# One decoder layer on one core: the chunks of packed feed-forward weights leave the value and first-product stages, and two of three attention steps take one

## The chip, the cores and the metric

The kernel runs on one core of a Trainium2 chip. The metric is the device time of one execution in microseconds (us); the median of three runs of the kernel before is 1728.56 us.

## What is computed

Input is 8 sequences of 256 tokens with 512 features. The layer is attention with 32 query heads, 8 key heads of size 128 and a sliding window of 64, a layer norm, a gated feed-forward with 1792 hidden features, and a second layer norm. Everything is float32. The feed-forward weights come as 4-bit codes with one scale per 64 weights:

```python
x = _layernorm(x + attn(x, wq, wk, wv, wo))
Wg = dequant_nf4(gate_q, gate_absmax, (M, HD))   # code table[q] * absmax per block of 64
Wu = dequant_nf4(up_q, up_absmax, (M, HD))
Wd = dequant_nf4(down_q, down_absmax, (HD, M))
h = jax.nn.silu(x @ Wg.T) * (x @ Wu.T)
x = _layernorm(x + h @ Wd.T)
```

## The kernel before

Each float32 factor is split in a high and a low part, and a product is three matmul passes (`PASSES`). TensorE (PE) is fed through PSUM, ScalarE (ACT) makes high parts, VectorE (DVE) and GpSimd (POOL) make low parts, and SyncE (SP) issues every DMA. Each engine works through a fixed list in program order; semaphores join them.

**Values.** `values(j)` for 16 token tiles, 24 matmuls each (384 in all, L639). ACT and DVE take each result (`take_v`) to a stage that SP stores to memory.

**Products.** Queries and keys come from a seven-product block scheme: a round `r` has slots 0 to 6, each 6 matmuls (L659), 40 rounds, 280 products. Two PSUM banks are shared, so ACT copies (`keep`, slots 0, 2, 4 and the copy after slot 5) and DVE sums (`combine`, after slots 1, 5 and 6, in the first 32 products after 4 in place of 5) must follow each other. Slot 3 waits for the sum after slot 1, slot 6 for the sum after slot 5. The first 32 products (`AHEAD`) run alone; the others are woven into the attention steps at places 0 to 4, four or five in a step.

**Steps.** There are 64 steps `n`, one per key-head group and sequence; steps 0 to 56 hold products. A busy step on PE is: `scores(n, 1)`, place 0, output projection of step n-2 (first half), place 1, its second half, `context(n-1)`, place 2, `scores(n+1, 0)`, place 3, `turn_probs(n)`, place 4. `turn_probs(n)` writes the banks that held the context of n-1, so it waits until DVE has made the low part of that (`split_context`, o_parts), and until POOL has normalised both halves of the probabilities. DVE in a step: `split_probs(n-1)`, `softmax_max(n, 1)`, `invert_sum(n, 0)`, place 0, `add_y(n-2, 0)`, place 1, `invert_sum(n, 1)`, `add_y(n-2, 1)`, `split_context(n-1)`, place 2, `softmax_max(n+1, 0)`, place 3, [chunk], place 4. POOL ends a step with the work of place 4, with a low part of an output weight where n mod 4 is 0, and with [chunk].

**Chunks.** The codes are unpacked in 84 chunks of 256 columns and parked in memory for the feed-forward. For one chunk SP loads codes (`load_codes`) and scales (`load_absmax`), ACT packs the codes to bytes (`pack`, L825) and makes 8 rows of pair values (`pair_values`, L911), DVE makes four bit planes (`take_bits`, L1140) and merges in three steps (`merge`, L1154), POOL scales and splits (`scale`, three instructions), and SP stores the result (`park`). Chunks below `MID` use one buffer of each kind: `pair_values(f)` waits until POOL has scaled chunk f-1, and `mid_chunk(f)` on SP is park(f-1), absmax(f), codes(f+1), in this order. The pair buffer also holds second-half activations in the switch steps 23 to 25 (`load_xs`).

Seven chunks lie in the value stage (`V_CHUNK`), four in the first products (`R_CHUNK`), 27 in the even steps from 2 to 56 but the switch (`MID_STEPS`), 46 in the feed-forward.

**Feed-forward.** 28 steps of 16.3 us on PE: 48 matmuls of gate and up (L795), then 24 of down for the step before (L814). The chunks go two or three to a step (`ffn_chunks`); `load_ffn` brings the next weight group at steps 1, 5, 9 and so on.

Of the kernel before, what the change touches and what calls it, by code (L numbers as in the profile page):

```python
# [59 lines left out]
SLOTS = 7  # L60
# [16 lines left out]
STEPS = G * B  # L77
# [32 lines left out]
SWITCH_STEPS = [n_ for n_, i_ in PLACED if SLOTS * SWITCH - 1 <= PLACED[n_, i_] <= SLOTS * (SWITCH + 1)]  # L110
V_CHUNK = {j_: f_ for f_, j_ in enumerate((3, 5, 7, 9, 11, 13, 15))}
R_CHUNK = {p_: len(V_CHUNK) + f_ for f_, p_ in enumerate((4, 11, 18, 25))}
FIRST_CHUNKS = len(V_CHUNK) + len(R_CHUNK)
MID_STEPS = [n_ for n_ in range(2, STEPS) if busy(n_) and n_ % 2 == 0 and not min(SWITCH_STEPS) <= n_ <= max(SWITCH_STEPS) + 1]
MID_CHUNK = {n_: FIRST_CHUNKS + f_ for f_, n_ in enumerate(MID_STEPS)}
MID = FIRST_CHUNKS + len(MID_STEPS)
LATE_STEPS = 22
# [13 lines left out]
def decoder_layer(nc, x, xT, w_units, w_v, w_o, codes, absmax, masks, identity, out):  # L131
    ctx = ExitStack()
    with ctx:
# [206 lines left out]
        def _(sp):  # L340
# [84 lines left out]
            def load_xs(slot):  # L425
                if slot >= 2:
                    sp.wait_ge(xc_lo, 2 * SLOTS + slot - 1)
                if slot == 0:

                    sp.wait_ge(w_split_ready, FIRST_CHUNKS + sum(n < min(SWITCH_STEPS) for n in MID_STEPS))  # L430
# [99 lines left out]
            for j in range(TT):  # L530
# [15 lines left out]
                store_v(2 * j)  # L546
                if j in V_CHUNK:
                    mid_chunk(V_CHUNK[j])
            store_v(2 * TT - 1)


            for p in range(AHEAD):
# [5 lines left out]
                after(p)  # L558
                if p in R_CHUNK:
                    mid_chunk(R_CHUNK[p])  # L560
                if p == 15:
# [12 lines left out]
            for n in range(STEPS):  # L574
# [3 lines left out]
                for place in PLACES:  # L578
                    if place == 1:
                        if n in MID_STEPS:  # L580
                            mid_chunk(MID_CHUNK[n])
                        elif n == MID_STEPS[-1] + 1:
                            park(MID - 1)
                    if place == 2 and n + 1 < STEPS:
                        load_v(n + 1)
                    if (n, place) in PLACED:
                        after(PLACED[n, place])
# [235 lines left out]
        def _(act):  # L823
# [74 lines left out]

            def pair_values(f, first, end):

                ck = Chunk(f)
                if first == 0:
                    act.wait_ge(bits_ready, f + 1)
                    if ck.before("pair"):
                        act.wait_ge(w_split_ready, f - ck.before("pair") + 1)
                    if FIRST_CHUNKS <= f < MID and MID_STEPS[f - FIRST_CHUNKS] > max(SWITCH_STEPS):

                        act.wait_ge(xc_lo, 3 * SLOTS)
                for k in range(first, end):
# [3 lines left out]
                if end == 8:  # L913
                    pair.then_inc(pairs_ready, 1)

# [57 lines left out]
            for j in range(TT):  # L973
                if j + 2 < TT:
                    split_xv(j + 2)
                if j == 2:
                    pack(0)
                take_v(2 * j)
# [6 lines left out]
                if j in V_CHUNK:  # L985
                    pair_values(V_CHUNK[j], 0, 8)
                    pack(V_CHUNK[j] + 1)
                take_v(2 * j + 1)
            for p in range(AHEAD):
                after(p)  # L990
                if p in (12, 13, 22, 23):
                    split_wo(0, (12, 13, 22, 23).index(p))
                if p in R_CHUNK:
                    pair_values(R_CHUNK[p], 0, 4)
                if p - 1 in R_CHUNK:
                    pair_values(R_CHUNK[p - 1], 4, 8)
                    pack(R_CHUNK[p - 1] + 1)
                if p == SLOTS * rounds_of(0) + 6:
                    split_qk(0)
            split_qk(1)  # L1000
            for n in range(STEPS + 2):
# [42 lines left out]
            def ffn(s):  # L1044
                chunks = list(ffn_chunks(s)) if s < FFN_STEPS else []
                if s < FFN_STEPS:
                    for c in range(2):
# [7 lines left out]
                        for f in chunks[c:c + 1]:  # L1055
                            pair_values(f, 0, 8)
                            if f + 1 < CHUNKS:
                                pack(f + 1)
# [6 lines left out]
                    for f in chunks[2:]:  # L1065
                        pair_values(f, 0, 8)
                        if f + 1 < CHUNKS:
                            pack(f + 1)
# [12 lines left out]
        def _(dve):  # L1081
# [157 lines left out]
            for j in range(TT):  # L1239
                if j + 2 < TT:  # L1240
                    split_xv(j + 2)
                if j == 2:
                    take_bits(0)
                take_v(2 * j)
# [6 lines left out]
                take_v(2 * j + 1)  # L1251
                if j - 1 in V_CHUNK:
                    merge(V_CHUNK[j - 1])
                    take_bits(V_CHUNK[j - 1] + 1)
            merge(V_CHUNK[TT - 1])
            take_bits(V_CHUNK[TT - 1] + 1)
            for p in range(AHEAD):
                after(p)
                if p - 3 in R_CHUNK:
                    merge(R_CHUNK[p - 3])  # L1260
                    take_bits(R_CHUNK[p - 3] + 1)
                if p == AHEAD - 2:
                    softmax_max(0, 0)
            for n in range(STEPS + 2):
# [120 lines left out]
        def _(pool):  # L1385
# [90 lines left out]
            for j in range(TT):  # L1476
# [8 lines left out]
                if j - 1 in V_CHUNK:  # L1485
                    scale(V_CHUNK[j - 1])
            scale(V_CHUNK[TT - 1])
            for p in range(AHEAD):
                after(p)
                if p in (12, 13, 22, 23):  # L1490
                    split_wo(0, (12, 13, 22, 23).index(p))
                if p - 3 in R_CHUNK:
                    scale(R_CHUNK[p - 3])
                if p == SLOTS * rounds_of(0) + 6:
# [89 lines left out]
```

## Time and profile before

| what | value |
|---|---|
| median of 3 runs | 1728.56 us (1726.89 to 1731.11) |
| the profiled execution's own time | 1730.29 us |
| its span | 1728.2 us |
| PE busy | 1600.1 us, 93% |
| DVE busy | 1209.0 us, 70% |
| ACT busy | 999.6 us, 58% |
| POOL busy | 1032.2 us, 60% |

The span is cut here in the value stage (to 111.5 us), the first products (to 213), the steps with products (to 1151), the last steps (to 1245) and the feed-forward. Busy shares are of one engine; an engine's idle time matters where PE waits for it.

### The profile page before, as it was taken

The page shows a single profiled execution, that of the slowest core. Times are in us where ns is not written, and L with a number is a line of the kernel's source. Part 1 is how long each engine was busy: PE and PEld are TensorE (multiplying, and loading weights), DVE is VectorE, ACT ScalarE, POOL GpSimd, SP SyncE. Part 2 cuts the span into 40 slices and gives each one's busy share as a digit, 9 for nine tenths or more (in the row PEclk, how much of TensorE's full clock was granted, in tenths as well). Part 3 has the DMA queues.
Part 4 walks back from the last instruction along what each step waited for, and adds up shares of the span by engine and source line. Part 5 has one row for each costly group of instructions (what it writes and reads, how often), then busy time and mean ns, then how long its engine had stood idle before and what let it go on. Part 6 is the DMA issues. An engine that isn't in the chain of part 4 may idle for free.

```text
span 1728.2 us, 25826 instructions
## 1 busy us (share of the span) xinstructions
PE 1600.1 (93%) x7792; PEld 1335.4 (77%) x7792; DVE 1209.0 (70%) x2731; ACT 999.6 (58%) x2952; POOL 1032.2 (60%) x1038
## 2 busy tenths in 40 slices
PE   8855799999999999999999999999999998999997
PEld 6644578788788778788788788788788886888885
DVE  6545478688778778787787877867767667577535
ACT  5534477676676676676676666656455444454312
POOL 2335677677777677777776776846035545454414
PEclk9988799999999999999999999999999999999998
DMA  8784454454554655565545545536132342323302
GB/s 283 246 292 156 144 186 150 144 167 145 165 160 141 197 174 151 155 220 191 156 140 172 164 138 161 160 116 220 52 117 82 122 138 70 131 76 136 113 1 97
DMA packets 169561, 260.51 MB, mean 151 GB/s; under 512 B 15056, under 2 KB 131920, under 8 KB 169424
## 3 DMA queue, kind: packets, MB, share of 16 engines
q1 hardware_dynamic: 169424, 258.86, 46.8%
q8 instruction: 64, 1.05, 0.2%
q14 instruction: 73, 0.60, 0.1%
HBM read 169.67 MB, written 89.13 MB: 150 GB/s over the span
## 4 chain that ended last, share of the span: by engine, by line
PE 71%; DVE 12%; DMA 5%; ACT 4%; issue 4%; POOL 2%; SPq 2%; DVEq 0%; ACTq 0%; POOLq 0%
PE ps L659 19%; PE ps L719 17%; PE ps L795 15%; PE ps L814 8%; PE ps L707 4%; DVE pair_value_mid L1154 3%; PE ps L674 3%; PE ps L694 2%; DVE probs L1169 2%; DMA code_sb_mid<-codes 1%; DMA qk_raw<-qk_scr 1%; PE ps L639 1%; DMA code_sb_late<-codes 1%; PE ps L676 1%; DVE c_sb L1086 1%
## 5 line engine op out<-in xcount | busy, mean ns | idle before, releaser
L659 PE MATMUL ps<-xc,wc 128*128 128x512 f32 x1680 | 458.3, 411 | 81.7 <-DVE c_sb L1086 56.0
L659 PEld LDWEIGHTS ps<-xc,wc 128*128 128x128 f32 x1680 | 307.8, 195 | 149.4 <-issue 67.4
L719 PE MATMUL ps<-wo_parts,o_parts 128*128 128x512 f32 x1536 | 370.5, 394 | 0.0
L719 PEld LDWEIGHTS ps<-wo_parts,o_parts 128*128 128x128 f32 x1536 | 291.6, 191 | 62.0
L795 PE MATMUL ps<-x_parts,ffn_w 128*128 128x512 f32 x1344 | 309.6, 389 | 0.0
L795 PEld LDWEIGHTS ps<-x_parts,ffn_w 128*128 128x128 f32 x1344 | 252.1, 188 | 52.3
L1387 POOL TENSOR_TENSOR hid<-hid_f,hid 128x512 fp32r<-128x512 f32 x56 | 101.5, 1831 | 270.6 <-ACT hid L825 270.6
L938 ACT ACTIVATE probs<-probs,neg_max 128x128 f32<-128x128 f32 x512 | 198.9, 397 | 101.8 <-DVE neg_max L1174 101.8
L1387 POOL TENSOR_TENSOR probs<-probs,row_inv 128x512 f32<-128x512 f32 x128 | 135.6, 1060 | 165.2 <-DVE row_inv L1180 164.2
L1086 DVE TENSOR_TENSOR acc<-ps,acc 128x512 f32<-128x512 f32 x240 | 158.7, 683 | 72.1 <-PE ps L719 63.8
L1387 POOL TENSOR_TENSOR q_parts<-qk_raw,q_parts 128x512 fp32r<-128x512 f32 x128 | 173.1, 1373 | 0.0
L814 PE MATMUL ps<-ffn_w,hid 128*128 128x512 f32 x672 | 158.5, 392 | 7.3 <-DVE acc L1086 7.3
L1154 DVE COPY_PREDICATED pair_value_late<-code_bits_late,pair_value_late 128x1024 f32<-128x1024 uint8 x138 | 156.8, 1136 | 7.9 <-ACT pair_value_late L911 4.8
L814 PEld LDWEIGHTS ps<-ffn_w,hid 128*128 128x128 f32 x672 | 127.0, 189 | 34.9 <-issue 7.3
L911 ACT ACTIVATE pair_value_late<-code_bits_late 128x256 f32<-128x256 uint8 x368 | 117.5, 405 | 49.1 <-POOL w_split_late L1387 46.6
L1154 DVE COPY_PREDICATED pair_value_mid<-code_bits_mid,pair_value_mid 128x1024 f32<-128x1024 uint8 (+2 forms) x114 | 134.3, 1178 | 2.6
L674 PE MATMUL ps<-k_parts,q_parts 128*128 128x256 f32 x512 | 126.5, 325 | 1.9 <-DVE row_max L1169 1.9
L1387 POOL TENSOR_TENSOR wc<-w_raw,wc 128x256 fp32r<-128x256 f32 x120 | 98.2, 821 | 46.8 <-ACT wc L825 46.6
L1051 ACT ACTIVATE silu_g<-ps 128x512 f32<-128x512 f32 x56 | 33.2, 594 | 159.6 <-PE ps L795 159.6
L1169 DVE CUSTOM_DVE_ANT_0 probs<-ps,probs 128x128 f32<-128x128 f32 x512 | 118.3, 287 | 4.4
L825 ACT ACTIVATE wc<-w_raw 128x256 fp32r<-128x256 f32 x200 | 81.9, 412 | 60.0 <-PE ps L659 58.7
L1086 DVE TENSOR_TENSOR c_sb<-ps,s_sb 128x512 f32<-128x512 f32 x120 | 81.9, 683 | 47.9 <-PE ps L659 30.5
(81 smaller groups left out, 2758.7 us busy)
## 6 DMA issues: line engine op xcount, KB each, us to landing
qk_scr<-c_sb SPq DMA_DIRECT2D x160, 256.0 KB, 3.0
qk_raw<-qk_scr SPq DMA_DIRECT2D x64, 640.0 KB, 4.8
v_parts<-v_scr SPq DMA_DIRECT2D x192, 128.0 KB, 2.6
ffn_w<-ffn_parts SPq DMA_DIRECT2D x21, 1024.0 KB, 8.6
w_raw<-w_units SPq DMA_DIRECT2D x40, 512.0 KB, 4.8
v_scr<-v_stage SPq DMA_DIRECT2D x32, 512.0 KB, 4.3
wo_raw<-w_o SPq DMA_DIRECT2D x32, 512.0 KB, 4.6
ffn_parts<-w_split_late SPq DMA_DIRECT2D x46, 256.0 KB, 2.8
```

Of the source, the lines that this page charges most:

```text
L659: mm = nc.tensor.matmul(to, wc[:, slot, s, k, :], xc[:, slot, m, k, :], start=(slot in (0, 1, 3) and k == 0 and n == 0), stop=(k == 1 and ...
L674: nc.tensor.matmul(score[:, j, :, :], q_parts[n % 2][:, HI, c, j, :], k_parts[n % 2][:, :, ws:ws + P], start=True, stop=False)
L719: mm = nc.tensor.matmul(Y[tt], o_parts[:, s, h, tt * P:(tt + 1) * P], wo_parts[:, (HQ * gq + h) % WO_RING, m, :], start=(h == 0 and k == 0 ...
L795: mm = nc.tensor.matmul(GU[2 * c + kind], w[:, st_, i, col:col + P], xp[tb // 2][:, mv, k, (tb % 2) * 512:(tb % 2) * 512 + 512], start=(k ...
L814: mm = nc.tensor.matmul(DOWN[tt], hid[(s - 1) % 2][:, st_, c, tt * P:(tt + 1) * P], w[:, mv, 4 + c, :], start=(c == 0 and n == 0), stop=(c ...
L825: return nc.scalar.activation(dst, src, ACT.Copy)
L911: pair = nc.scalar.activation(ck.buffer("pair")[:, k, :], ck.buffer("bits")[:, 0, :], ACT.Copy, bias=base, scale=slope)
L938: e = nc.scalar.activation(at_, at_, ACT.Exp, bias=neg_max[:, c, j:j + 1], scale=SCALE, accum_out=row_sum[:, c, j:j + 1])
L1086: return nc.vector.tensor_tensor(dst, a, b, ALU.add)
L1154: nc.vector.copy_predicated(view[:, :, 0, :], ck.buffer("bits")[:, level:level + 1, :].broadcast_to([P, 8 >> level, CW]), view[:, :, 1 << ...
L1169: m = nc.vector.tensor_tensor_reduce(out=tile, in0=score[:, j, 0, :], in1=tile, scale=1.0, scalar=-3.4e38, op0=ALU.add, op1=ALU.max, accum ...
L1387: return nc.gpsimd.tensor_tensor(dst, a, b, op)
```

## The change

No chunk lies beside values and first products any more (`V_CHUNK` and `R_CHUNK` are gone; codes 0 are packed after product 14 and their bits taken after product 16). Of the steps 2 to 56 those with n mod 3 = 2 or 0 take a chunk, the switch left out, and step 56: 35 in all. The other 49 go to the feed-forward, with three chunks in steps 4, 8, 13, 17 and 21 (before: 10 and 21). In a chunk step ACT makes its eight pair rows in one run after place 0 and packs the next codes right behind it, both ahead of `exps(n, 1)`; DVE merges after place 1, ahead of `invert_sum(n, 1)`, and not after place 3; SP issues `mid_chunk` ahead of the transfers of place 0, not of place 1. POOL's `scale` stays at the end of the step.

```diff
-V_CHUNK = {j_: f_ for f_, j_ in enumerate((3, 5, 7, 9, 11, 13, 15))}
-R_CHUNK = {p_: len(V_CHUNK) + f_ for f_, p_ in enumerate((4, 11, 18, 25))}
-MID_STEPS = [n_ for n_ in range(2, STEPS) if busy(n_) and n_ % 2 == 0 and not min(SWITCH_STEPS) <= n_ <= max(SWITCH_STEPS) + 1]
+MID_STEPS = [n_ for n_ in range(2, STEPS) if busy(n_) and n_ % 3 != 1 and not min(SWITCH_STEPS) <= n_ <= max(SWITCH_STEPS) + 1]
...
                 for place in PLACES:
-                    if place == 1:
+                    if place == 0:
                         if n in MID_STEPS:
                             mid_chunk(MID_CHUNK[n])
...
-                if j in V_CHUNK:
-                    pair_values(V_CHUNK[j], 0, 8)
-                    pack(V_CHUNK[j] + 1)
...
                 placed(0)
                 if n in MID_STEPS:
-                    pair_values(MID_CHUNK[n], 0, 4)
+                    pair_values(MID_CHUNK[n])
+                    if MID_CHUNK[n] + 1 < MID:
+                        pack(MID_CHUNK[n] + 1)
                 if n < STEPS:
                     exps(n, 1)
                 placed(1)
-                if n in MID_STEPS:
-                    pair_values(MID_CHUNK[n], 4, 8)
...
-                if n in MID_STEPS[:-1]:
-                    pack(MID_CHUNK[n] + 1)
...
                 placed(1)
+                if n in MID_STEPS:
+                    f = MID_CHUNK[n]
+                    merge(f)
+                    if f + 1 < MID:
+                        take_bits(f + 1)
                 if n < STEPS:
                     invert_sum(n, 1)
...
                     placed(3)
-                    if n in MID_STEPS:
-                        f = MID_CHUNK[n]
-                        merge(f)
-                        if f + 1 < MID:
-                            take_bits(f + 1)
                     placed(4)
```

## Rows read from the trace of the kernel before

**Rows 1.** Busy time by stage: stretch, its length, then each engine.

```profile
core 0: us, PE busy (x) PEld busy (x) DVE busy (x) ACT busy (x) POOL busy (x), PEclk, DMA share, GB/s
0.00:111.50 111.50, 94.33 (x384) 75.24 (x385) 63.15 (x94) 56.49 (x127) 40.52 (x43) 0.97 0.81 271
...
234.80:1150.60 915.80, 879.27 (x4576) 745.55 (x4576) 705.47 (x1862) 625.16 (x1941) 658.54 (x675) 0.99 0.52 161
```

**Rows 2.** Timeline of PE, values and first products: start, length, what.

```profile
12.43 46.83 PE L639 MATMUL ps<-wv,xv 128*128 128x512 f32 x204 [0.43 <-DVE wv L1083]
...
111.53 2.88 PE L659 MATMUL ps<-xc,wc 128*128 128x512 f32 x12
133.97 2.90 PE L659 MATMUL ps<-xc,wc 128*128 128x512 f32 x6 [19.56 <-ACT s_sb L825]
...
142.98 7.08 PE L659 MATMUL ps<-xc,wc 128*128 128x512 f32 x30 [0.78 <-ACT s_sb L825]
```

**Rows 3.** DMA issues up to 225 us: count, KB each, median us to landing.

```profile
x_raw<-xT SPq DMA_DIRECT2D x4, 1024.0 KB, 6.9
...
acc<-x SPq DMA_DIRECT2D x4, 512.0 KB, 11.6
```

**Rows 4.** Timeline of PE, starts of steps 37 to 39 (the L674 rows).

```profile
818.95 0.28 PE L674 MATMUL ps<-k_parts,q_parts 128*128 128x256 f32 x1
...
835.39 0.28 PE L674 MATMUL ps<-k_parts,q_parts 128*128 128x256 f32 x1
...
848.25 1.03 PE L694 MATMUL ps<-ident,probs 128*128 128x128 f32 x8
...
850.65 0.28 PE L674 MATMUL ps<-k_parts,q_parts 128*128 128x256 f32 x1
...
854.75 2.90 PE L659 MATMUL ps<-xc,wc 128*128 128x512 f32 x6 [3.06 <-DVE c_sb L1086]
```

**Rows 5.** Timeline of ACT and DVE in step 38.

```profile
840.22 1.32 ACT L911 ACTIVATE pair_value_mid<-code_bits_mid 128x256 f32<-128x256 uint8 x4
...
843.11 0.18 DVE L1180 RECIPROCAL row_inv<-row_sum 128x4 f32<-128x4 f32 x1 [1.53 <-ACT probs L938]
...
844.82 1.29 DVE L1083 TENSOR_TENSOR o_parts<-ps,o_parts 128x512 fp32r<-128x512 f32 x2 [0.76 <-ACT o_parts L825]
...
849.25 3.91 DVE L1154 COPY_PREDICATED pair_value_mid<-code_bits_mid,pair_value_mid 128x1024 f32<-128x1024 uint8 x3
```

**Rows 6.** End of POOL's scale of steps 38 and 48, and PE's start of step 49.

```profile
855.36 0.73 POOL L1387 TENSOR_TENSOR w_split_mid<-pair_value_mid,w_split_mid 128x256 fp32r<-128x256 f32 x1
...
1027.55 0.74 POOL L1387 TENSOR_TENSOR w_split_mid<-pair_value_mid,w_split_mid 128x256 fp32r<-128x256 f32 x1
...
1019.56 0.28 PE L674 MATMUL ps<-k_parts,q_parts 128*128 128x256 f32 x1
```

**Rows 7.** SP's issues of one `mid_chunk`, and the landing of all codes from 213 to 1150 us.

```profile
839.22 0.57 SPq L396 DMA_DIRECT2D ffn_parts<-w_split_mid  x1
...
841.33 0.58 SPq L383 DMA_DIRECT2D code_sb_mid<-codes  x1
...
DMA to landing us min/median/max: 2.6/3.7/5.4
```

**Rows 8.** Three merges with POOL idle, three beside POOL's hidden low parts, all bit planes.

```profile
121.65 2.52 DVE L1154 COPY_PREDICATED pair_value_mid<-code_bits_mid,pair_value_mid 128x1024 f32<-128x1024 uint8 x3
...
1406.19 4.47 DVE L1154 COPY_PREDICATED pair_value_late<-code_bits_late,pair_value_late 128x1024 f32<-128x1024 uint8 x3
...
L1140 DVE TENSOR_TENSOR code_bits_mid<-code_u_mid,bit_of 128x256 int32<-128x256 int32 x38 | 34.3, 903 | 3.9
```

**Rows 9.** The one long stall of the feed-forward, ACT and PE.

```profile
1427.62 0.42 ACT L825 ACTIVATE code_u_late<-code_sb_late 128x256 uint8<-128x256 uint8 x1 [5.79 <-DMA code_sb_late<-codes]
...
1441.57 7.21 PE L814 MATMUL ps<-ffn_w,hid 128*128 128x512 f32 x24 [6.50 <-DVE acc L1086]
```

More of the change, by code:

```diff
@@ L110 @@
 SWITCH_STEPS = [n_ for n_, i_ in PLACED if SLOTS * SWITCH - 1 <= PLACED[n_, i_] <= SLOTS * (SWITCH + 1)]
-V_CHUNK = {j_: f_ for f_, j_ in enumerate((3, 5, 7, 9, 11, 13, 15))}
-R_CHUNK = {p_: len(V_CHUNK) + f_ for f_, p_ in enumerate((4, 11, 18, 25))}
-FIRST_CHUNKS = len(V_CHUNK) + len(R_CHUNK)
-MID_STEPS = [n_ for n_ in range(2, STEPS) if busy(n_) and n_ % 2 == 0 and not min(SWITCH_STEPS) <= n_ <= max(SWITCH_STEPS) + 1]
-MID_CHUNK = {n_: FIRST_CHUNKS + f_ for f_, n_ in enumerate(MID_STEPS)}
-MID = FIRST_CHUNKS + len(MID_STEPS)
+MID_STEPS = [n_ for n_ in range(2, STEPS) if busy(n_) and n_ % 3 != 1 and not min(SWITCH_STEPS) <= n_ <= max(SWITCH_STEPS) + 1]
+MID_CHUNK = {n_: f_ for f_, n_ in enumerate(MID_STEPS)}
+MID = len(MID_STEPS)
 LATE_STEPS = 22
@@ L428, in load_xs @@
                 if slot == 0:
-                    sp.wait_ge(w_split_ready, FIRST_CHUNKS + sum(n < min(SWITCH_STEPS) for n in MID_STEPS))
+                    sp.wait_ge(w_split_ready, sum(n < min(SWITCH_STEPS) for n in MID_STEPS))
                 what = X_SECOND[slot]
@@ L546, in _ @@
                 store_v(2 * j)
-                if j in V_CHUNK:
-                    mid_chunk(V_CHUNK[j])
             store_v(2 * TT - 1)
@@ L558, in _ @@
                 after(p)
-                if p in R_CHUNK:
-                    mid_chunk(R_CHUNK[p])
                 if p == 15:
@@ L897, in pack, with pair_values @@
                 copy(ck.buffer("u8")[:, :], low_bytes).then_inc(packed, 1)
-            def pair_values(f, first, end):
+            def pair_values(f):
                 ck = Chunk(f)
[L902 to L909, printed above, removed]
+                act.wait_ge(bits_ready, f + 1)
+                if ck.before("pair"):
+                    act.wait_ge(w_split_ready, f - ck.before("pair") + 1)
+                if f < MID and MID_STEPS[f] > max(SWITCH_STEPS):
+                    act.wait_ge(xc_lo, 3 * SLOTS)
+                for k in range(8):
                     base, slope = code_lines()[k]
@@ L912, in pair_values @@
                                                 bias=base, scale=slope)
-                if end == 8:
-                    pair.then_inc(pairs_ready, 1)
+                pair.then_inc(pairs_ready, 1)
             def split_qk(n):
@@ L975, in _ @@
                     split_xv(j + 2)
-                if j == 2:
-                    pack(0)
                 take_v(2 * j)
@@ L984, in _ @@
                         split_w(0, slot)
-                if j in V_CHUNK:
-                    pair_values(V_CHUNK[j], 0, 8)
-                    pack(V_CHUNK[j] + 1)
                 take_v(2 * j + 1)
@@ L992, in _ @@
                     split_wo(0, (12, 13, 22, 23).index(p))
[L993 to L997, printed above, removed]
+                if p == 14:
+                    pack(0)
                 if p == SLOTS * rounds_of(0) + 6:
@@ L1055, in ffn @@
                         for f in chunks[c:c + 1]:
-                            pair_values(f, 0, 8)
+                            pair_values(f)
                             if f + 1 < CHUNKS:
@@ L1065, in ffn @@
                     for f in chunks[2:]:
-                        pair_values(f, 0, 8)
+                        pair_values(f)
                         if f + 1 < CHUNKS:
@@ L1241, in _ @@
                     split_xv(j + 2)
-                if j == 2:
-                    take_bits(0)
                 take_v(2 * j)
@@ L1251, in _ @@
                 take_v(2 * j + 1)
[L1252 to L1256, printed above, removed]
             for p in range(AHEAD):
                 after(p)
-                if p - 3 in R_CHUNK:
-                    merge(R_CHUNK[p - 3])
-                    take_bits(R_CHUNK[p - 3] + 1)
+                if p == 16:
+                    take_bits(0)
                 if p == AHEAD - 2:
@@ L1484, in _ @@
                             split_w(0, slot)
-                if j - 1 in V_CHUNK:
-                    scale(V_CHUNK[j - 1])
-            scale(V_CHUNK[TT - 1])
             for p in range(AHEAD):
@@ L1491, in _ @@
                     split_wo(0, (12, 13, 22, 23).index(p))
-                if p - 3 in R_CHUNK:
-                    scale(R_CHUNK[p - 3])
                 if p == SLOTS * rounds_of(0) + 6:
```

## Prediction

> **What bounds the kernel now.** I read the busy time by stage first, then PE's timeline in each stage for its gaps, and then, for each gap, the timelines of the engines it waited for. PE sets the end nearly everywhere; what differs is how often it is kept waiting.
>
> In the value stage PE is busy 94.3 of 111.5 us [rows 1]. Where nothing stops it, 204 matmuls take 46.83 us, 0.2296 each [rows 2]. Then, after the first two products, PE waits 19.56 us for ACT, whose list still holds takes of values and chunk work [rows 2]. In the first products PE needs 7.08 us for five and then has one gap of 0.78 us in a round [rows 2]; yet from 133.97 to the start of step 0 at about 212.7 it needs 79 us for 30 products, because each of the four chunks there puts its merges ahead of a sum that PE waits for.
>
> In the steps PE is busy 879 of 915.8 us for steps 2 to 56 [rows 1]. A step of four products takes 15.26 us and one of five 16.44 when nothing stops PE (steps 38 and 37, [rows 4]). The main loss is in every step with n mod 8 = 7: slot 5 sits at place 4 of the even step before, its sum on DVE stands behind the merges of 3.91 us [rows 5], and the product of slot 6 waits 3.06 us and then runs its 6 matmuls in 2.90 us, not 1.62 [rows 4]. The same gap comes seven times. Idle time of PE is 36.5 us [rows 1]; the slowed matmuls behind the gaps add, by my estimate, about half as much again, so steps 2 to 56 lose some 56 us.
>
> In the feed-forward PE loses 8.3 us once: step 10 has three chunks and its codes land late, behind the weights of the next group; ACT waits 5.79 us for them, and PE then waits 6.50 us for DVE and starts slowly [rows 9].
>
> **The head: -60 us.** Eleven chunks go; DVE's merges there (2.52 us for three, [rows 8]), the bit planes, ACT's 8 pair rows and their waits for codes with them. Values: 12 matmuls are done by 12.43 us; the other 372 at 0.2296 us end at 97.8 (now 111.5). The next wait in line is ACT's first `keep`, which needs the stored sums of the last x block. Tile 12 comes at about 76 us; 6.9 us for the block to land [rows 3], about 5 for four POOL sums, 3 to issue, some 5 to store: 96 at the least. The accumulator loads share the queues in that stretch (11.6 us to land, [rows 3]) and could make it 108. The DMA share is 0.81 now [rows 1] and less data (3 of 30 MB) goes in less time, so I take 103 for the third product, not 96. Then 30 products at 1.39 us (five in 7.08, [rows 2]), a gap of 0.78 in each of 4.3 rounds and one `scores`: 46 us, step 0 at 149. ACT then reaches the split of the second query block before it has landed, which the chunk work hid: its load waits for the first split on POOL; 3.5 us. So 212.7 - 149 - 3.5 = 60. Bounds: 50 and 67.
>
> **The feed-forward: -6 us.** Three chunks more. The three-chunk steps are now 4, 8, 13, 17 and 21, none just behind a weight load, so the 8.3 us go. Step 21 has three chunks already and its period is 0.2 us over the others; I charge 0.3 for each new one and 1 us for steps 14 and 18, where a late load meets a late ACT. Bounds: -8 and +8 (one such stall as today's stays and one is new).
>
> **The steps: +39 us.** The gap of the n mod 8 = 7 steps goes, as the merges no longer stand between places 3 and 4. Of the 56 us only the short gaps of the other phases stay, 6 us. What comes instead is read from step 38, which starts at 835.39 and is followed at 850.65 [rows 4]. I write times from a step's start.
>
> First of a pair (18 steps; 56 and the first of each pair). ACT starts the pair rows at 4.8 [rows 5]; eight instead of four take 2.6 us (twice 1.32). Merges start at 7.5. POOL has nothing to do there, as its next work waits for `invert_sum(n, 1)` behind the merges, so I take 2.52 us for the merges [rows 8] and 0.5 for the bits: 10.6. From the row-sum inverse to the end of o_parts DVE needs 2.0 us of work (0.18, 0.69, 1.29, overlapped; [rows 5]): 12.6. `turn_probs` starts now at 848.25 - 835.39 = 12.9. So most of these steps just fit. Where SP is late (n mod 4 = 1, its queue held by `load_wo` until POOL's last work of the step before) the codes land late for `pack`, and where slots 5 and 6 sit at places 2 and 3 or 3 and 4 the sum is late: I take 0.7 us as mean, 13 us in all. Lower bound 0, upper 2.0, if the merges take today's 3.91.
>
> Second of a pair (17 steps). Here the single buffers bite. POOL ends the scale of the chunk before at 5.4 us into the next step for step 38 (856.09 - 850.65) and at 8.7 for step 48 (1028.29 - 1019.56) [rows 4, 6]. Call it E. `pair_values` waits for it; so does SP's park, and codes follow park by 2.1 us [rows 7] and land 3.7 us later: E + 5.8. `pack` 0.4, then `exps(n, 1)` 1.6, held back behind both: E + 7.9; inverse, sum, o_parts: E + 10.1. The queue behind it: on ACT the context copies, on SP the stores of place 0 and the next values, which have over 10 us to spare. `turn_probs` is due at 12.9, so PE loses E - 2.8. E should be a little less than today, as POOL is no longer slowed by merges beside it but starts its later work later: I take 5.4, and 0.3 more on the mean for the slots 5 and 6: 2.9 us, 49 in all. Bounds: E 4.4 and 7.4, so 1.9 and 4.9.
>
> Sum 13 + 49 + 6 = 68 us of gaps, times 1.4 for the slow matmuls behind them (3.06 cost 4.3 or more in rows 4; short gaps cost less): 95, against 56 now: +39. The eight added chunks cost nothing but this: DVE, 705 us busy [rows 1], gets 8 times 4.4 us in 916. The switch steps may gain 1 us; left out.
>
> **Sum.** 1730.3 - 60 - 6 + 39 = 1703.3, against the profiled execution's own time, which lies 1.7 us over the median. For the median: 1702.
>
> **A rule on the merges.** Three merges take 2.52 us with POOL idle and 4.47 beside its work, bit planes 903 ns on the mean [rows 8]. The Trainium skill, SBUF — State Buffer, section "Who interferes with whom", says that a DVE instruction with two SBUF inputs and a GpSimd instruction that reads SBUF exclude each other. By that rule the moved merges are quick only if POOL is really idle then; if not, it is the rival C.
>
> **Rivals.** A, the other side: POOL ends as late as it does today, E = 7 (between 5.4 and 8.7, [rows 6]), since `normalize(n, 1)` and all that follows now wait for the merges. Then each second of a pair loses 4.5, not 2.9: 17 x 1.6 x 1.4 = 38 us, 1740. It decides from E = 6.6 on, where the gain is gone. For it: POOL's busy 659 of 916 us and its late end in step 48. Against it: in step 38 it has idle time before its query splits. 0.23.
>
> B, the chain at E is hidden more than I think (codes at the lower landing time of 2.6, E at 4.4): 2.1 us less, 17 x 2.1 x 1.4 = 50, 1652 to 1675. 0.14.
>
> C, merges of 3.91 and bits of 0.9 as now: 18 x 1.3 x 1.4 = 33 us, less where a step has five products: 1726. 0.10.
>
> D, the head is held by transfers (third product at 111 or later, rounds as now slowed by stores): 20 us less gain, 1722. 0.09.
>
> E, gains and losses cancel by other small waits: 0.04.
>
> **How the numbers follow.** A measurement of this kernel tells 0.3%, 5.2 us, from no change. My case has 0.40 and spans 1685 to 1720: all faster. A: slower 0.20, same 0.03. B: faster 0.14. C: faster 0.04, same 0.04, slower 0.02. D: faster 0.04, same 0.03, slower 0.02. E: 0.02 same, 0.02 slower. Faster 0.62, same 0.12, slower 0.26. The range leaves out one in ten on each side: 1668 to 1745; of my case alone 1685 to 1720.
>
> **What the profile after would show.** Third product near 103 us and step 0 near 149. No gap of 3 us in steps with n mod 8 = 7 unless it is the second of a pair. In second steps ACT waits for POOL's w_split_mid and for codes ahead of L825, and PE's gap stands ahead of L694 (or of a product behind it), 2 to 4 us, none in the first steps. Three merges in the steps at 2.5 us. No feed-forward period over 18 us. The forecast is wrong if steps 2 to 56 take more than 975 us (now 915.8) or less than 935, or if step 0 starts after 160.

## The result, and the profile after

The changed kernel takes 1720.6 us (median of 6 runs, 1714.1 to 1723.5) against 1729.5 (6 runs, 1726.9 to 1733.5) before. The ratio is 0.9938, 95% interval 0.9914 to 0.9962: 0.6% faster, where 1.5% was forecast (1702 against 1728.56). Its profiled run took 1714.2 us, the low end of its runs; the one before took 1730.3, 0.8 over its median. So the profiles differ by 16 us and the medians by 9.

Busy time by stage, after (columns as in [rows 1]): values, first products to the start of step 0, steps 2 to 56, the last steps, the feed-forward.

```profile
0.00:97.10 97.10, 89.57 (x384) 73.15 (x385) 46.59 (x76) 42.40 (x76) 30.44 (x31) 1.00 0.91 314
97.10:154.20 57.10, 48.39 (x202) 37.35 (x200) 21.70 (x42) 26.77 (x60) 34.49 (x41) 0.97 0.63 205
176.20:1137.20 961.00, 888.93 (x4576) 750.18 (x4575) 691.86 (x1897) 647.21 (x2013) 641.29 (x699) 0.98 0.51 158
1137.20:1228.00 90.80, 84.43 (x484) 71.89 (x483) 69.36 (x225) 54.40 (x176) 42.75 (x40) 1.00 0.44 144
1228.00:1712.20 484.20, 463.44 (x2049) 381.11 (x2047) 311.38 (x439) 214.29 (x573) 223.22 (x209) 0.99 0.30 102
```

The start of step 2 came 58.6 us earlier (176.2, was 234.8). Steps 2 to 56 took 45.2 more (961.0, was 915.8 in [rows 1]), the last steps 3.9 less (94.7 before), the feed-forward 1.3 more (482.9 before). Together that is -16.0.

PE in the head, after (start, length, what, [idle before]):

```profile
97.13 2.88 PE L652 MATMUL ps<-xc,wc 128*128 128x512 f32 x12
102.43 5.96 PE L652 MATMUL ps<-xc,wc 128*128 128x512 f32 x18 [2.42 <-ACT s_sb L818]
109.16 10.00 PE L652 MATMUL ps<-xc,wc 128*128 128x512 f32 x42 [0.78 <-ACT s_sb L818]
```

The third product starts at 102.4, not 133.97, and 2.42 us stand where 19.56 stood [rows 2]; after it short gaps of 0.55 to 0.78 us follow, and no four long ones.

In the steps the loss is not where it was. What PE waited for from 177 to 1080 us, after (us in total, times, longest):

```profile
PE ps L687 <- DVE o_parts L1064: 33.7, 13, 6.3
PE ps L652 <- DVE c_sb L1067: 16.6, 16, 4.7
```

Before, from 213 to 1150 us, `turn_probs` (L694, now L687) waited 1.1 us in all and the products 35.0 for DVE's sums. And ACT, then SP, after, from 177 to 1135 us:

```profile
ACT code_u_mid L818 <- DMA code_sb_mid<-codes: 81.5, 29, 6.5
...
ACT pair_value_mid L903 <- POOL w_split_mid L1360: 13.7, 8, 2.7
...
SPq L393 <- POOL w_split_mid L1360: 50.2, 16, 4.5
```

The costliest wait of ACT is for codes: 29 of 34 packs stand in it. ACT's own wait for POOL's scale, with which the predicted chain begins, is a sixth of that; SP's wait for the same scale, ahead of `park` and so of the codes, is 50.2 us. Of the 81.5 us of ACT, 41.1 lie in the 17 second steps of a pair and 40.4 in first steps, where no scale is waited for. Step 33, the worst (starts at 712.2), shows how it runs: SP, ACT, DVE, PE.

```profile
716.44 0.35 SPq L479 DMA_DIRECT2D wo_raw<-w_o  x1
...
717.82 1.40 SPq L463 DMA_DIRECT2D qk_raw<-qk_scr  x1
...
721.39 0.60 SPq L380 DMA_DIRECT2D code_sb_mid<-codes  x1
...
718.70 2.56 ACT L903 ACTIVATE pair_value_mid<-code_bits_mid 128x256 f32<-128x256 uint8 x8 [2.08 <-issue]
727.34 0.42 ACT L818 ACTIVATE code_u_mid<-code_sb_mid 128x256 uint8<-128x256 uint8 x1 [6.08 <-DMA code_sb_mid<-codes]
...
721.29 2.60 DVE L1135 COPY_PREDICATED pair_value_mid<-code_bits_mid,pair_value_mid 128x1024 f32<-128x1024 uint8 x3 [0.79 <-ACT pair_value_mid L903]
727.78 0.42 DVE L1121 TENSOR_TENSOR code_bits_mid<-code_u_mid,bit_of 128x256 int32<-128x256 int32 x1 [3.90 <-ACT code_u_mid L818]
...
731.43 1.94 PE L687 MATMUL ps<-ident,probs 128*128 128x128 f32 x8 [6.27 <-DVE o_parts L1064]
```

The merges end at 723.9, in good time. SP comes late, since `load_wo` waited for POOL until 716.4; codes issued at 721.4 land at 727.3, and behind `pack` stand `exps(n, 1)`, then the context copies, then PE. Step 35 is the first of a pair and loses 3.94 us behind a pack that waits 5.6 us for codes; steps 17 and 41, first ones too, lose 4.49 and 4.26.

The feed-forward has no 8.3-us stall any more [rows 9], but from step 3 to 22 ten periods lie between 16.6 and 18.4 us instead of 16.3 (steps are counted from 0; the first and the last of the ten were long before too). Four of the others, steps 5, 9, 14 and 18, come right behind a new three-chunk step and are 6.0 us too long together. In the other four, steps 7, 11, 15 and 19, ACT waited 5.7 to 8.4 us for codes issued behind a weight group; they are 3.2 us too long. Step 5 of PE, with the third chunk of step 4: ACT, DVE and PE:

```profile
1315.13 2.56 ACT L903 ACTIVATE pair_value_late<-code_bits_late 128x256 f32<-128x256 uint8 x8 [6.08 <-POOL w_split_late L1360]
...
1318.03 0.42 DVE L1121 TENSOR_TENSOR code_bits_late<-code_u_late,bit_of 128x256 int32<-128x256 int32 x1 [5.08 <-ACT code_u_late L818]
1318.37 2.60 DVE L1135 COPY_PREDICATED pair_value_late<-code_bits_late,pair_value_late 128x1024 f32<-128x1024 uint8 x3
1320.86 2.48 DVE L1067 TENSOR_TENSOR acc<-ps,acc 128x512 f32<-128x512 f32 x4
...
1321.69 5.72 PE L807 MATMUL ps<-ffn_w,hid 128*128 128x512 f32 x24 [1.82 <-DVE acc L1067]
```

No code is late here. The feed-forward has two pair buffers, and the third chunk's pair rows wait 6.08 us until POOL has scaled one free; merges and additions on DVE, then PE, come behind them.

### The profile page after: what moved, and what is told of

It is laid out like the page before. It is cut to its first block, busy times and chain, and to the rows that moved or that the text cites. A ratio compares the mean times of both kernels' runs of the same rounds, so it can differ in the third digit from the quotient of the medians.

```text
span 1712.2 us, 25826 instructions
## 1 busy us (share of the span) xinstructions
PE 1595.2 (93%) x7792; PEld 1330.7 (78%) x7792; DVE 1154.9 (67%) x2731; ACT 1001.9 (59%) x2952; POOL 989.9 (58%) x1038
## 4 chain that ended last, share of the span: by engine, by line
PE 42%; POOL 15%; DMA 11%; DVE 10%; ACT 10%; issue 7%; SPq 4%; DVEq 0%; ACTq 0%; POOLq 0%
PE ps L652 11%; PE ps L788 8%; PE ps L712 8%; DMA code_sb_mid<-codes 5%; PE ps L807 4%; PE ps L632 4%; POOL q_parts L1360 3%; DMA code_sb_late<-codes 3%; ACT pair_value_late L903 3%; ACT probs L929 2%; PE ps L700 2%; SPq L387 2%; PE ps L687 2%; POOL wo_parts L1360 2%; POOL hid L1360 2%
## 5 line engine op out<-in xcount | busy, mean ns | idle before, releaser
L712 PE MATMUL ps<-wo_parts,o_parts 128*128 128x512 f32 x1536 | 365.6, 391 | 0.0
L712 PEld LDWEIGHTS ps<-wo_parts,o_parts 128*128 128x128 f32 x1536 | 287.3, 188 | 59.9
L903 ACT ACTIVATE pair_value_late<-code_bits_late 128x256 f32<-128x256 uint8 x392 | 125.5, 404 | 89.8 <-POOL w_split_late L1360 79.7
L1135 DVE COPY_PREDICATED pair_value_late<-code_bits_late,pair_value_late 128x1024 f32<-128x1024 uint8 x147 | 165.1, 1123 | 8.1 <-ACT pair_value_late L903 4.8
L1360 POOL TENSOR_TENSOR q_parts<-qk_raw,q_parts 128x512 fp32r<-128x512 f32 x128 | 168.2, 1335 | 0.0
L669 PE MATMUL ps<-k_parts,q_parts 128*128 128x128 f32 x512 | 114.6, 224 | 0.0
L1360 POOL TENSOR_TENSOR wc<-w_raw,wc 128x256 fp32r<-128x256 f32 x120 | 89.6, 748 | 42.2 <-ACT wc L818 41.5
L1135 DVE COPY_PREDICATED pair_value_mid<-code_bits_mid,pair_value_mid 128x1024 f32<-128x1024 uint8 (+2 forms) x105 | 92.2, 878 | 31.4 <-ACT pair_value_mid L903 29.0
L667 PEld LDWEIGHTS ps<-k_parts,q_parts 128*128 128x128 f32 x512 | 98.2, 192 | 17.4 <-issue 6.1
```

The lines of the kernel that those rows point to most:

```text
L667: nc.tensor.matmul(score[:, j, :, :], q_parts[n % 2][:, HI, c, j, :], k_parts[n % 2][:, :, ws:ws + P], start=True, stop=False)
L669: mm = nc.tensor.matmul(score[:, j, 0, :], q_parts[n % 2][:, LO, c, j, :], k_parts[n % 2][:, HI, ws:ws + P], start=False, stop=True)
L712: mm = nc.tensor.matmul(Y[tt], o_parts[:, s, h, tt * P:(tt + 1) * P], wo_parts[:, (HQ * gq + h) % WO_RING, m, :], start=(h == 0 and k == 0 ...
L1135: nc.vector.copy_predicated(view[:, :, 0, :], ck.buffer("bits")[:, level:level + 1, :].broadcast_to([P, 8 >> level, CW]), view[:, :, 1 << ...
L1360: return nc.gpsimd.tensor_tensor(dst, a, b, op)
```

## Experiments

Each ratio is to the kernel before, timed beside the variant, with its 95% interval. "Changed kernel" is the one of the diff ahead of the prediction. Stage lengths from the profiled run of each, in us; "to feed-forward" is from the end of step 56 to the feed-forward, and the last column is the median time of the runs:

| kernel | step 0 at | steps 2 to 56 | to feed-forward | feed-forward | time |
|---|---|---|---|---|---|
| before | 212.7 | 915.8 | 94.7 | 482.9 | 1729.5 |
| changed | 154.2 | 961.0 | 90.8 | 484.2 | 1720.6 |
| e2 scale early | 153.8 | 968.4 | 92.3 | 484.3 | 1724.1 |
| e3 pack and bits late | 155.2 | 903.0 | 90.3 | 486.0 | 1656.7 |
| e4 merges late | 154.7 | 1016.4 | 99.7 | 486.6 | 1776.6 |
| e5 additions first | 152.9 | 964.0 | 90.0 | 483.5 | 1724.5 |
| e6 bits late | 155.0 | 967.5 | 92.0 | 485.4 | 1724.9 |
| e7 = e3 + e5 | 155.1 | 901.1 | 92.7 | 486.9 | 1659.2 |
| e8 = e3, 39 chunks | 157.4 | 911.3 | 93.4 | 475.1 | 1659.9 |
| e9 = e3 + e2 | 152.6 | 887.4 | 94.9 | 485.7 | 1644.5 |
| e10 = e3, 38 chunks | 154.0 | 908.4 | 90.9 | 483.4 | 1658.8 |
| e11 codes first | 153.5 | 940.2 | 90.7 | 484.6 | 1691.3 |
| e12 = e9, 39 chunks | 155.1 | 890.5 | 93.7 | 474.5 | 1635.7 |
| e13 = e11 + e2 | 155.2 | 936.2 | 91.1 | 483.6 | 1695.0 |

### e1: the changed kernel again

> The changed kernel again, nothing edited. Its six timed runs so far lie in two groups, 1714.1 and 1720.4 to 1723.5 us, and the profiled one was of the lower group. Theory 1 (the upper group is the usual one and loses its 6 us in one place): some profile shows a stretch that is longer by about 6 us. Theory 2 (small differences everywhere): the stages all differ by parts of a us. Expected ratio to the kernel before 0.994, time 1714 to 1724 us.

1721.3 us (1716.2 to 1726.6, 7 runs), ratio 0.9951 (0.9932 to 0.9970). The runs spread over 10 us again, some near 1716 and most above 1720; the profile of one at 1716.2 is like the one shown. What sets the spread stays open. Each profile is of a single run, so differences of 2 or 3 us in the table above are not read. The changed kernel's own profile is of a run 6 us under its median, that of e13 is 6 under, those of e4 and e11 are 7 and 4 over theirs.

### e2: POOL scales the chunk earlier

```diff
                 normalize(n, 1)
+                if n in MID_STEPS:
+                    scale(MID_CHUNK[n])
                 placed(1)
```
(and not behind place 4)

> One edit to the changed kernel: GpSimd scales a chunk right behind normalize(n, 1), not at the end of the step; nothing is left out. Theory (what my prediction said of the second step of a pair: its pair rows and its codes wait for the scale of the chunk before, which ends 4 to 8.7 us into the step): the scale then ends at 14 to 15 us of its own step, before the next one starts, the waits of ScalarE for w_split_mid go, and steps 2 to 56 fall from 961 us by 20 to 30 us, the whole to about 1690 to 1698 us. Rival (the order on VectorE alone, merges ahead of the row-sum inverse, makes the gaps): ScalarE's wait goes and the gaps of TensorE stay; under 8 us gained. Rival 2 (GpSimd's later work, 2.3 us later in each chunk step, delays the next query parts): slower than the changed kernel.

1724.1, ratio 0.9966 (0.9954 to 0.9978): no gain, so the theory fails. The wait for the scale is gone from ACT's waits, and the wait for codes has grown:

```profile
ACT code_u_mid L818 <- DMA code_sb_mid<-codes: 102.1, 27, 9.2
```

The scale's 2.2 us now stand in front of POOL's splits of queries and keys, and `load_qk`, ahead of `mid_chunk` on SP, waits for those (SP waited 151 us for them in the changed kernel and 207 here, 177 to 1135 us). The scale now ends 2.1 us before a second step begins, not 5.7 us into it (means of 17), and yet the codes land 10.8 us into the step, as they did. So E alone is not what PE pays for.

### e3: pack and bit planes back behind place 3

```diff
                     pair_values(MID_CHUNK[n])
-                    if MID_CHUNK[n] + 1 < MID:
-                        pack(MID_CHUNK[n] + 1)
...
                 placed(3)
+                if n in MID_STEPS[:-1]:
+                    pack(MID_CHUNK[n] + 1)
```
(`take_bits` on DVE moves likewise; pair rows and merges stay early)

> One edit to the changed kernel: the next chunk's codes are packed (ScalarE) and its bits taken (VectorE) after place 3, as in the kernel before, and not ahead of exps(n, 1) and invert_sum(n, 1); pair rows and merges stay early. Theory 1 (the landing of the codes, scale end + 5.8 us, sets the second step of a pair): gaps of 4 us shrink by the 2.8 us between E + 10.1 and E + 7.3, 13 such steps, 25 to 40 us less, 1680 to 1697 us. Theory 2 (the pair rows' own wait for the scale sets it and the codes come on top only where the step before had load_wo): 8 to 15 us less, 1705 to 1712 us.

1656.7 us (1654.6 to 1658.7), ratio 0.9575 (0.9556 to 0.9594), better than the 1680 to 1697 of theory 1. Steps 2 to 56 fall from 961.0 to 903.0, below the 915.8 of the kernel before, with eight chunks more than there. ACT waits for no codes at all, and PE's waits (177 to 1080 us) are

```profile
PE ps L652 <- DVE c_sb L1067: 19.4, 18, 3.3
PE ps L687 <- DVE o_parts L1064: 9.1, 5, 2.1
```

PE's idle time in the steps falls by 41 us and the stretch by 58: 1.4 of stretch for 1 of gap. Most of the gaps that go lie in chunk steps: first steps of a pair fall from 20.0 to 3.6 us, second ones from 42.9 to 17.3.

### e4: merges and bit planes back behind place 3

```diff
                 placed(1)
-                if n in MID_STEPS:
-                    f = MID_CHUNK[n]
-                    merge(f)
-                    if f + 1 < MID:
-                        take_bits(f + 1)
...
                     placed(3)
+                    if n in MID_STEPS:
+                        f = MID_CHUNK[n]
+                        merge(f)
+                        if f + 1 < MID:
+                            take_bits(f + 1)
```

> One edit to the changed kernel: merges and bits back behind place 3, as before; pair rows and pack stay early. Theory (the early merges pay: no sum of slot 5 behind them, and no contention with GpSimd): three merges cost 3.5 to 3.9 us again, not 2.6, each step with slot 5 at place 4 and a chunk loses 4.9 us, but turn_probs is no longer behind the merges; 10 to 25 us slower than the changed kernel, 1730 to 1745 us. Rival (merging early costs as much as it saves): within 5 us of it.

1776.6, ratio 1.0278 (1.0252 to 1.0303), worse than expected: with the pack early, early merges are worth some 55 us. The merges, changed kernel and then e4 (busy, mean ns):

```profile
L1135 DVE COPY_PREDICATED pair_value_mid<-code_bits_mid,pair_value_mid 128x1024 f32<-128x1024 uint8 (+2 forms) x105 | 92.2, 878 | 31.4 <-ACT pair_value_mid L903 29.0
```

```profile
L1135 DVE COPY_PREDICATED pair_value_mid<-code_bits_mid,pair_value_mid 128x1024 f32<-128x1024 uint8 (+2 forms) x105 | 141.8, 1351 | 2.4
```

The same 105 merges take 50 us less when early. In the changed kernel POOL was idle beside the three merges of 29 chunks, 2.60 us each time on the mean, and worked during those of the other six, 3.20; in e4 it worked beside all 35, and three merges took 4.12. Early merges also no longer delay a product's sum (39.8 us of PE's waits in e4, 16.6 in the changed kernel, 177 to 1080 us). How the 55 us divide between the two was not measured.

### e5 and e7: the additions ahead of the third chunk's merges

```diff
-                    for f in chunks[2:]:
-                        if f + 1 < CHUNKS:
-                            take_bits(f + 1)
-                        merge(f)
                 if s > 0:
...
                             last_norm(FINAL + 1 + tb)
+                for f in chunks[2:]:
+                    if f + 1 < CHUNKS:
+                        take_bits(f + 1)
+                    merge(f)
```

> The changed kernel with one part moved: in a feed-forward step with three chunks DVE takes the bits and does the merges of the third behind the additions of the down result, not ahead of them. Theory 1: PE's 7.8 us ahead of the down matmuls (L807 in the page after), released by DVE's additions, are the cost of the third chunk; then the feed-forward falls from 484.2 us to 476 to 479 and the time from 1721 to 1713 to 1716 (ratio to the kernel before 0.990 to 0.993). Theory 2: ACT's pair rows and the late codes of the third chunk hold the next step anyway, so the wait moves to the gate and up matmuls: 483 to 485 us, time 1719 to 1723.

> Pack and bit planes of the next codes behind place 3, and in the feed-forward the third chunk's merges behind the additions: both moves together. If they are independent, the time is 1656.7 less what the second one gives alone (5 to 8 us): 1649 to 1652. If the feed-forward wait only moves, 1655 to 1658.

e5: 1724.5, ratio 0.9942 (0.9919 to 0.9964), feed-forward 483.5; e7: 1659.2, ratio 0.9573 (0.9547 to 0.9598), 486.9. The wait only moves, theory 2 in both, with times 1 us over its ranges: the periods behind three-chunk steps are 16.3 us again, and those with codes behind a weight group grow (in e5 five of 17.6 to 19.1 us, one in four steps, the first of them nearly as long before). Step 7 of e5, SP, ACT, DVE, PE:

```profile
1339.25 1.71 SPq L380 DMA_DIRECT2D code_sb_late<-codes  x1
...
1350.19 0.42 ACT L818 ACTIVATE code_u_late<-code_sb_late 128x256 uint8<-128x256 uint8 x1 [8.77 <-DMA code_sb_late<-codes]
...
1350.98 4.45 DVE L1135 COPY_PREDICATED pair_value_late<-code_bits_late,pair_value_late 128x1024 f32<-128x1024 uint8 x3
...
1356.16 5.69 PE L807 MATMUL ps<-ffn_w,hid 128*128 128x512 f32 x24 [2.54 <-DVE acc L1067]
```

SP issued these codes at 1339.25, right behind three weight loads of 1 MB each, and they landed 10.9 us later, against a median of 3.2 us for the codes of the changed kernel's feed-forward. The merges then meet POOL's work and take 4.45 us.

### e6: only the bit planes late

```diff
                     merge(f)
-                    if f + 1 < MID:
-                        take_bits(f + 1)
...
                     placed(3)
+                    if n in MID_STEPS[:-1]:
+                        take_bits(MID_CHUNK[n] + 1)
```

> The changed kernel with DVE's bit planes of the next chunk moved back behind place 3; ACT's pack stays right behind the pair rows, ahead of exps(n, 1). It parts the wait for codes into ACT's and DVE's. Theory 1: what costs is that ACT's queue stands at pack until the codes land, so that exps(n, 1) is late; DVE waits for the same thing a little later and adds only its 0.9 us. Then steps 2 to 56 stay at 950 to 961 us (961.0 in the changed kernel) and the time is 1711 to 1722. Theory 2: DVE's wait ahead of invert_sum is what counts; then it gets most of what the run with both parts moved back got (903 us, time 1657): 1660 to 1680.

1724.9, ratio 0.9953 (0.9937 to 0.9970): no gain. Steps 2 to 56 take 967.5 us: theory 1, and a little over its range, as is the time. DVE no longer waits for the packed codes (23.3 us in the changed kernel) but for the exponentials behind them, from 177 to 1135 us:

```profile
DVE row_inv L1161 <- ACT probs L929: 60.9, 32, 5.6
```

That was 21.8 us in the changed kernel. It is ACT, standing at `pack`, that makes the step late.

### e11 and e13: codes loaded ahead of park and scales

```diff
             def mid_chunk(f):
+                if f + 1 < MID:
+                    load_codes(f + 1)
                 if f > 0:
                     park(f - 1)
                     load_absmax(f)
-                if f + 1 < MID:
-                    load_codes(f + 1)
```
(e13: and the scale early, as in e2)

> The changed kernel with one thing moved: in mid_chunk SP issues the load of the next codes ahead of the store of the chunk before and of the scales, so that it no longer stands behind the wait for POOL's scale (E). Pack, bit planes and merges stay early. Theory 1: the prediction's chain, scale end, park, codes, pack, exps(n, 1), is right in that the codes are late because SP waits for the scale; they now land about 4 us earlier, ACT waits only for the scale itself, and the second steps lose 2 us less: 17 times 2.3 times 1.4 is 55, steps 2 to 56 at 906 to 925 us, time 1665 to 1685. Theory 2: SP comes late for another reason (the query and key load of the next step, which waits for POOL's splits, and the output weights), so the codes land less than 2 us earlier: steps at 940 to 958 us, time 1702 to 1718.

> The changed kernel with the codes loaded ahead of park and scales, and POOL's scale right behind normalize(n, 1); pack, bit planes and merges stay early. Each alone gave 1691 (codes first) and 1724 us (scale early). Theory 1: the two waits of a second step, for the scale and for the codes behind it, are all that the early pack costs; with both gone steps 2 to 56 take 885 to 905 us and the time is 1642 to 1662. Theory 2: the early pack stays the wrong place because SP itself reaches mid_chunk late (the query and key load ahead of it waits for POOL's splits, which the early scale pushes back 2 us), in the steps behind the output weights above all: 915 to 940 us, time 1668 to 1692.

e11: 1691.3, ratio 0.9770 (0.9739 to 0.9800), between the two theories, with its steps of 940.2 us at the edge of theory 2; e13: 1695.0, ratio 0.9810 (0.9790 to 0.9830), 3 us over the range of its theory 2. ACT's waits for codes in e11, then in e13:

```profile
ACT code_u_mid L818 <- DMA code_sb_mid<-codes: 42.3, 16, 5.4
```

```profile
ACT code_u_mid L818 <- DMA code_sb_mid<-codes: 70.4, 26, 8.1
```

Freed from the wait for the scale, the codes land 7.9 us into a second step on the mean, not 10.8, ACT's wait for them halves, and steps 2 to 56 give back 21 of the 58 us. For the rest the rows point at SP, which no run tests alone: ahead of `load_qk`, which precedes `mid_chunk`, it stood 143.8 us in e11 and 197.3 in e13 for POOL's query splits (148.6 in the changed kernel, 177 to 1110 us in all three). These totals are no price, as e9 has 199 us of this wait (177 to 1135 us) and is fast: the wait costs where something needed soon stands behind it. In e11 the codes follow that load of 640 KB at once, and their median time to landing is 4.7 us, not 3.6. Codes loaded a whole step ahead, into a second buffer, would test the rest; no run did. With the codes early, the early scale gains nothing.

### e9: pack late and scale early

> Pack and bit planes late (the run at 1656.7 us), and in addition POOL scales the chunk right behind normalize(n, 1) and not at the step's end. Theory 1: with the code wait gone, the wait for POOL's scale of the chunk before (E, ACT's pair rows in the second step of a pair) is what is left; taking it away brings steps 2 to 56 from 903 to 890 to 897 us and the time to 1643 to 1652. Theory 2: E costs nothing by then, and the scale in front of POOL's other work makes the query and key splits late: 903 to 912 us, 1657 to 1667.

1644.5 us, ratio 0.9506 (0.9488 to 0.9525). Theory 1, at the fast end: steps 2 to 56 fall from 903.0 to 887.4. So E has a price, some 15 us by the profiles and 12 by the medians, but only once the codes don't stand in the way. In the 17 second steps of a pair PE's gaps fall from 17.3 us (e3) to 7.4.

### e8, e10 and e12: more chunks in the steps

In `MID_STEPS` the condition `n_ % 3 != 1` becomes, for e8 and e12:

```diff
-n_ % 3 != 1
+n_ % 4 != 1
```

and for e10:

```diff
-n_ % 3 != 1
+(n_ % 3 != 1 or n_ in (28, 40, 52))
```

> Pack and bit planes late as in the run at 1656.7 us, and a chunk in every step from 2 to 56 whose number is not 1 mod 4 (the switch left out): 39 in place of 35, in runs of three steps, 45 in the feed-forward, where one step has three. Theory 1: with the code wait out of the way a chunk costs its work only, and the steps behind load_wo, which are late on SP, are spared: steps 2 to 56 stay at 903 plus or minus 5 us, the feed-forward falls to 476 to 479: 1647 to 1653. Theory 2: the single buffers still bind (pair rows wait for POOL's scale of the chunk before, whose end lies up to 8 us in the next step) and in runs of three steps the lateness adds up: steps 2 to 56 at 915 to 930, time 1662 to 1680.

> Pack and bit planes late, and chunks in steps 28, 40 and 52 besides the 35 of the changed kernel: 38 in the steps, 46 in the feed-forward, which then has two steps with three chunks and not five. Each three-chunk step costs 1 to 3 us by the periods so far (16.9 to 18.4 against 16.3, in it and the step behind it). Theory 1: the three added chunks cost 1 us each and the feed-forward gives back 8: 1649 to 1653. Theory 2: an added chunk makes a run of five steps in a row with single buffers, 3 us each: 1656 to 1660.

> The fastest version so far (pack and bit planes late, scale early, 1644.5 us) with 39 chunks in the steps and 45 in the feed-forward. With the scale late the same four chunks cost 8 us in steps 2 to 56 and 3 in the last steps, and the feed-forward gave back 11. Theory 1: that cost came from POOL's late scale in runs of three steps; with the scale early a chunk costs 1 us or less: steps 2 to 56 at 887 to 892, feed-forward 475, time 1634 to 1640. Theory 2: an added chunk costs its 2 us whatever POOL does, since ACT and DVE carry it: 1642 to 1647.

e8: 1659.9, ratio 0.9579 (0.9564 to 0.9593). Four chunks cost the steps 8.3 us and step 0 and the last steps 5 more by these two profiles, and give the feed-forward 10.9 back: between the two theories. e10: 1658.8, ratio 0.9588 (0.9565 to 0.9611); three chunks cost 5.4 us, between the 1 and the 3 us each of its theories, and the feed-forward gains only 2.6, because with 46 chunks the third chunk of a step falls behind a weight load, as in [rows 9], and one period of 24.2 us comes. PE in that step of e10:

```profile
1370.78 8.14 PE L807 MATMUL ps<-ffn_w,hid 128*128 128x512 f32 x24 [5.22 <-DVE acc L1067]
```

e12: 1635.7 us (1635.1 to 1637.8), ratio 0.9468 (0.9451 to 0.9485), the fastest kernel here. Its steps took 3.1 us more than those of e9 for four chunks, not 8.3: theory 1, the price of a chunk in a run of three steps was mostly POOL's late scale. Steps, then feed-forward, of e12:

```profile
177.10:1067.60 890.50, 871.50 (x4576) 740.95 (x4575) 734.28 (x1917) 663.11 (x2058) 677.23 (x717) 0.99 0.55 173
1161.30:1635.80 474.50, 460.94 (x2049) 381.54 (x2047) 298.66 (x419) 199.93 (x528) 211.53 (x194) 0.99 0.29 98
```

PE is idle 19 us in 890.5, where the changed kernel has 72 in 961.0.

## Why the prediction was off, point by point

In short: the feed-forward term was mis-sized by 7.3 us and the steps by 6.2. The sum of the steps came out close although its reason was only part of the truth: the packs wait for codes in every kind of chunk step, and not just behind E.

**Direction and size.** The forecast was faster, and 1720.6 lies in the range of 1668 to 1745; the time was off by 18.6 us, so that a gain of some 27 us was forecast and 9 came. By the profiled run's own time, 1703.3 was forecast and 1714.2 came: the terms below account for those 10.9 us (head 1.4, feed-forward 7.3, steps 6.2, last steps -3.9). The other 7.7 lie in where a profiled run stands among the runs: I put the median 1.3 us below it, and it is 6.4 above.

**The feed-forward, -6: this step failed.** It was +1.3, so 7.3 us of the miss. The 8.3-us stall did go. Mis-sized is "0.3 for each new one and 1 us for steps 14 and 18", 2.2 us together. With 45 chunks (e8, e12) the stage takes 474.5 to 475.1 us, which is also 482.9 less the stall; with 49 it takes 483.5 to 486.9. So the added chunks cost some 9 us. In the changed kernel the four new three-chunk steps (4, 8, 13, 17) make the period behind them 2.1, 2.0, 1.0 and 0.9 us too long, because ACT's third pair rows wait some 6 us for POOL to free a pair buffer; step 21, still at 0.3, was not typical. Steps 7, 11, 15 and 19, with codes landing late behind weights, add 3.2 us; I had counted none for them. e5 and e7 show that DVE's order is not the cause, as the loss only moves; that POOL's scale is the cause behind three-chunk steps is read from rows, and no run moved it. "No feed-forward period over 18 us" failed with this: two have 18.3 and 18.4.

**The steps, +39: +45.2.** Gaps of 68 us were forecast and 72.1 came, and that is in part luck, as errors of +7, -6 and +3 us in the three parts nearly cancel. The factor 1.4 agrees with e3 (58 us of stretch for 41 of gaps) but is no constant: e11 gives 21 for 20. The gap of n mod 8 = 7 is gone where the step is no second of a pair. The parts: first of a pair 20.0 us, not 13, second 42.9, not 49, the others 9.2, not 6. "None in the first steps" is wrong: steps 5, 17, 29, 41 and 53, behind `load_wo`, have 11.4 us between them, and step 35 has 3.9. I knew of the late SP there and gave it 0.7 us as mean; it is 1.1.

**The chain at E.** E, the end of POOL's scale of the chunk before, is 5.7 us into the step on the mean of 17 second steps (5.4 forecast), between 3.7 and 8.5. In 16 of the 17 SP issues the codes 1.9 to 2.0 us behind it (2.1 forecast), and they land at 10.8 on the mean, near the forecast E + 5.8. So this link is real, but PE does not lose E - 2.8: steps 18 and 42, with E of 5.6 and 5.9, lose 0.4 and 0.5 us, step 33 with 6.4 loses 6.3. The premise that failed is that E alone makes the early `pack` costly. In step 33 E is 6.4 and the codes land at 15.1; in first steps, where no E is waited for, they land at 8.9 on the mean and up to 13.4. e2 took E away and gained nothing, e11 took it out of the codes' way and gained 21 us of steps, e3 took the codes out of ACT's way and gained 58. The wait that counts is `pack` on ACT, ahead of `exps(n, 1)`, for codes which the same step loads into a single buffer; SP's place behind `load_qk` and `load_wo` makes it long (step 33 shows it; no run tests it alone), with E as one part. e9 prices E by itself: 12 to 15 us.

**The head, -60: -58.6 by the start of step 2.** Third product at 102.4 (103), step 0 at 154.2 (152.5, which is 149 and 3.5 for the second query block). Of this, 0.8 us is a slip in the sum: five products in 7.08 us are 1.42 each, not 1.39. Rival D didn't come.

**Left out:** the last steps got 3.9 us shorter; their old 94.7 us held no named loss, and the variants lie between 90.0 and 94.9 (e4 99.7), so no cause is claimed.

**The rivals.** A needed E = 7; it was 5.7. C needed slow merges; three took 2.7 us on the mean (2.52 forecast), as POOL was idle beside 29 of 35. e4 shows what C feared, 1351 ns on the mean for a merge behind place 3 against 878. The Trainium skill, SBUF — State Buffer, "Who interferes with whom", states that a DVE instruction with two SBUF inputs contends with a GpSimd instruction that reads SBUF, over a port pair under an exclusive lock. The trace agrees that they slow each other, with 2.60 us for three merges beside an idle POOL and 4.12 beside its work; that it is a lock, no row shows. B, the chain hidden, didn't come; e3's 1656.7 lies in its range, but because the pack was taken out of the way.

## What to carry to other kernels

An operation that waits for a load belongs in the list where its result is first needed, behind all that doesn't need the load: moved from ahead of the exponentials to behind place 3, a 0.42-us pack and the bit planes on it gave back 58 us, and the bit planes alone nothing (e6). When work is moved earlier, ask of each piece whether its input is earlier too: merges had theirs, pair rows waited 13.7 us in all for POOL, and the packs 81.5 for codes. A wait that is masked by a longer one can be worth nothing alone and something afterwards (the early scale: no gain in e2, then 12 us in e9), so single removals should be tried again once the largest is gone.

## What the runs showed that I had not expected

A short load's landing time went with what its queue was given just before: in the steps the codes landed in a median of 3.6 us behind park and scales, and in 4.7 right behind the 640 KB of queries and keys (up to 8.6). In the feed-forward, codes issued right behind a weight group took 10.9 us in e5. And the feed-forward's cost did not follow the number of chunks: 45, 46 and 49 took 475, 483 and 484 to 487 us, since 46 put its one extra chunk where the weights come.
